# Router logits of a four-stage audio tower: the weight as the stationary operand, four tiles in four column groups, transposed back

## The chip, the core and the metric

The program runs on one core of a Trainium2 chip. A core has five engines that run side by side and meet only at semaphores: TensorE (PE in the rows; PEld is its loading of the stationary operand), VectorE (DVE), ScalarE (ACT), GpSimd (POOL) and SyncE (SP, which here only issues transfers). The metric is the time of one execution in microseconds.

## The reference, cut to what matters

Everything is float32. Five steps follow one another: a pooling of token pairs, a recurrent attention, an MLP, a second attention, and an MLP of eight experts of which each token uses two. The change is in the choice of the two experts:

```python
E, C, F, K = (8, 192, 768, 2)
flat = x.reshape(-1, Cc)                  # 64 x 128 tokens of 192 channels, layer-normed
logits = flat @ router_w.T                # 8 logits for each token
probs = jax.nn.softmax(logits.astype(jnp.float32), axis=-1)
top_w, top_i = jax.lax.top_k(probs, K)
```

## The kernel before

All tokens fit into 16 groups of four tiles, each of 128 tokens. A tower of stages works on them in rounds (`rounds`, `stages`): in round i, group i+1 is pooled (`gn`), group i goes through the first attention (`ga`), i-1 through its end and the first MLP (`gb`), i-2 through keys, queries and the first scores (`gc`), i-3 through the rest of the second attention and the router (`gr`), and on VectorE i-4 through the end of the router (`gs`). Each engine has its own `round_`, a list of calls written by hand, and that list is the order in which the engine works: an engine whose next instruction waits for a semaphore does nothing else. Rounds i = 3 to 18 have a router (16 of them), and the first 14 of these also have an MLP up-projection in the same round; the last two have none. Behind the tower the experts run over gathered rows; the change does not touch that part.

The router stage of one round, on TensorE, is woven into the up-projection of the MLP (`b_mlp_up(gb, m)`, m = 0 to 5, lines 695 and 700; ScalarE's `b_gelu`, line 1063, empties its two PSUM banks, and for m >= 2 `b_mlp_up` waits for the gelu of m-2, `hid_ready`):

- `r_transposes` turns the layer-normed tokens into `hTC` (channels on the partitions). ScalarE copies it from PSUM (`transposed`, line 1057).
- `r_logits` (line 820) holds 128 tokens of `hTC` as the stationary operand and lets 8 columns of the router weight move past: 4 tiles x 2 pieces of the 192 channels. Each float32 matmul is two instructions, so 16 in a round.
- VectorE's `r_pick` (lines 1608 to 1625) takes the two largest logits of each token and writes `picked`, which tells the experts chosen.
- `r_places` (lines 835 to 838) counts on TensorE, with five small bf16 matmuls, which place each token has in its expert's list. It waits for `picked_ready`. The next `b_mlp_up(gb, 4)` stands behind it.
- VectorE's `r_place` makes the places into row numbers, and POOL's `r_scatter` sends the rows out.

ScalarE's weights are loaded by nine transfers that it issues at the start (line 1164), the router's among them.

Of the kernel before, what the change touches and what calls it, by code (L numbers as in the profile page):

```python
# [45 lines left out]
def build_tower(nc, a, out):  # L46
# [34 lines left out]
    with ExitStack() as ctx:  # L81
# [15 lines left out]
        def sg(name, shape, dt=F32):  # L97
            return towers.enter_context(nc.sbuf_tensor(name, shape, dt))
# [26 lines left out]
        w_ao = sg("w_ao", [P, 2, C])  # L125
        gam = sg("gam", [P, 2, HC])
        gamma = sg("gamma", [P, HC])
        w_router = sg("w_router", [P, KC, E])


        xt = sg("xt", [P, G, 2 * C])
# [126 lines left out]
        def ring(depth, name, shape, dt=F32):  # L258
# [18 lines left out]
        first_is = ring(LB, "first_is", [P, ES])  # L277


        names = """tok_in weights_in passed gaps_zeroed ident_ready pool_consts dve_consts  # L280
            x_loaded x_diffed dT_psum dT_ready tok_psum tanh_ready
            a_stats a_rstd a_hn a_hT_psum a_hT xr_ready xk_ready xv_ready r_psum k_psum v_psum
            tanh_r_ready k_ready v_ready
# [4 lines left out]
            res_ready qkv_psum qkv_out qk_stats qk_rstd q_norm k_norm kT_psum kT_ready qT_psum qT_ready  # L288
            scores_psum max_ready exp_ready vpad_ready oT_psum oT_ready aproj_psum hF_ready h_stored
            r_stats r_rstd r_hn r_hT_psum r_hT r_twice  # L290
            logits_psum picked_ready base_ready tokens_ready place_psum gap_ready egap_ready slots_ready scattered
            counts_psum pad_tile_ready pads_ready pads_stored table_ready
            b1_in b1_psum b1_ready b1_stored
            w_high w_low w2_split e_xT_psum x_high x_low e_up_psum e_hid e_hid_low e_down_psum
# [13 lines left out]
        def stand_alone(engine):  # L308

            engine.sem_inc(S["passed"], 1)
# [71 lines left out]
        def chunked(w, ap):  # L384


            return [(w[:, 0], ap[0:P]), (w[:, 1], ap[CL:C])]
# [161 lines left out]
        def _(pe):  # L549
# [141 lines left out]
            def b_mlp_up(g, m):  # L691
                pe.wait_ge(S["b_hT"], g + 1)
                if m >= 2:
                    pe.wait_ge(S["hid_ready"], FM * g + m - 1)
                nc.tensor.matmul(ps[:, 2 + m % 2, :], w_up[:, m % 2, m * P:(m + 1) * P], hTB[:, m % 2, :],  # L695
                                 start=True, stop=False)
                if m % 2:
                    for n in range(2):
                        q = m - 1 + n
                        nc.tensor.matmul(ps[:, 2 + n, :], w_up[rest(n), 1 - n, q * P:(q + 1) * P],  # L700
                                         hTB[rest(n), 1 - n, :], start=False,
                                         stop=True).then_inc(S["up_psum"], 1)
# [110 lines left out]
                                            start=(c == 0), stop=(c == 1))  # L813
                last.then_inc(S["aproj_psum"], 1)

            def r_logits(g):
                pe.wait_ge(S["r_hT"], g + 1)
                for k, rows in enumerate((slice(0, P), rest(0))):
                    for t in range(G):
                        last = nc.tensor.matmul(ps[:, 6, t * E:(t + 1) * E], hTC[rows, k, t * T:(t + 1) * T],  # L820
                                                w_router[rows, k, :], start=(k == 0 and t == 0),
                                                stop=(k == KC - 1 and t == G - 1))
                last.then_inc(S["logits_psum"], 1)

            def r_places(g):

# [15 lines left out]
            def round_(i):  # L842
                gn, ga, gb, gc, gr, _ = stages(i)
                if gr is not None: c_queries(gr, 3, gc)
                if ga is not None: a_k(ga)
                if gr is not None: c_values(gr, 1, gc)
                if gr is not None: c_scores(gr, 3, 0)
                if gr is not None: c_project(gr, 0)
                if gr is not None: c_scores(gr, 3, 1)
                if gr is not None: c_project(gr, 1)  # L850
                if gr is not None: c_values(gr, 2, gc)
                if ga is not None: a_v(ga)
                if gc is not None: c_transposes(gc)
                if gr is not None: c_project(gr, 2)
                if gc is not None: c_qkv(gc, (0, 1))
                if gr is not None: c_values(gr, 3, gc)
                if gn is not None: a_delta(gn)
                if gr is not None: c_project(gr, 3)
                if gc is not None: c_qkv(gc, (2, 3))
                if gb is not None: b_transposes(gb)  # L860
                if gn is not None: a_scores(gn)
                if gb is not None: b_mlp_up(gb, 0)
                if gr is not None: r_transposes(gr, gc)
                if gb is not None: b_mlp_up(gb, 1)
                if gr is not None: r_logits(gr)
                if gb is not None: b_mlp_up(gb, 2)
                if gb is not None: b_mlp_up(gb, 3)
                if gr is not None: r_places(gr)
                if gb is not None: b_mlp_up(gb, 4)
                if gb is not None: b_mlp_up(gb, 5)  # L870
                if gc is not None: c_keys(gc, gr)
                if gb is not None: b_mlp_down(gb, (0,))
                if gb is not None: b_mlp_down(gb, (1,))
                if gc is not None: c_queries(gc, 0)
                if gb is not None: b_mlp_down(gb, (2,))
                if gc is not None: c_scores(gc, 0, 0)
                if gc is not None: c_scores(gc, 0, 1)
                if gb is not None: b_mlp_down(gb, (3,))
                if ga is not None: a_project(ga, gn)
                if gc is not None: c_queries(gc, 1, gb)  # L880
                if gc is not None: c_scores(gc, 1, 0)
                if gn is not None: a_hidden(gn)
                if gc is not None: c_scores(gc, 1, 1)
                if gc is not None: c_queries(gc, 2, gb)
                if gc is not None: c_values(gc, 0, gb)
                if gc is not None: c_scores(gc, 2, 0)
                if gn is not None: a_r(gn)
                if gc is not None: c_scores(gc, 2, 1)
# [68 lines left out]
        def _(act):  # L957
# [136 lines left out]
            def r_twice(g):  # L1094
                act.wait_ge(S["r_hn"], g + 1)
                nc.scalar.activation(hnR_twice, hnR[:, :, CH:C], ACT.Copy).then_inc(S["r_twice"], 1)

            def r_gap(g):
                act.wait_ge(S["gap_ready"], g + 1)
                if not isinstance(g, int) or g > 0:  # L1100
                    act.wait_ge(S["scattered"], 16 * 2 * G * g)
                nc.scalar.activation(rowR[:, :, 0], gap[:, :], ACT.Tanh, scale=-0.5).then_inc(S["egap_ready"], 1)

            def round_(i):
# [41 lines left out]
                if gr is not None: transposed(gr, "r", hTC, 4)  # L1146
                if gb is not None: b_gelu(gb, 0)
                if gb is not None: b_gelu(gb, 1)
                if gr is not None: r_twice(gr)
                if gc is not None: c_k_norm(gc)  # L1150
                if gb is not None: b_gelu(gb, 2)
# [6 lines left out]
                (w_ao[:, 0, :], a["L1_attn_WoT"][0:P, :]),  # L1158
                (w_ao[0:C - P, 1, :], a["L1_attn_WoT"][P:C, :]),
                (w_ao[C - P:C - P + 1, 1, :], row(a["L1_attn_bo"])),  # L1160
                *chunked(w_router, a["L1_ffn_routerT"]),
            ]
            for dst, src in loads:
                act.dma_start(dst, src).then_inc(S["weights_in"], 16)
            assert len(loads) == N_LOADS - SP_LOADS, len(loads)
# [45 lines left out]
        def _(pool):  # L1211
# [5 lines left out]
            pool.sem_inc(S["ident_ready"], 1)  # L1217
            nc.gpsimd.memset(gam[:, :, :], 0.0).then_inc(S["gaps_zeroed"], 1)
            pool.wait_ge(S["gaps_zeroed"], 1)
            init.link(nc.gpsimd.memset(ones_bf[:, :], 1.0))  # L1220

            init.link(nc.gpsimd.affine_select(out=before[:, :], in_=ones_bf[:, :], compare_op=ALU.is_gt, fill=0.0,
# [115 lines left out]
        def _(dve):  # L1338
# [260 lines left out]
            def r_pick(g):  # L1599

                if isinstance(g, int) and g == NG - 2:
                    pad_fill()
                link = route.link
                route.begin(g)
                dve.wait_ge(S["logits_psum"], g + 1)
                stand_alone(dve)
                for t in range(G):
                    last = nc.vector.max(top8[:, t, :], ps[:, 6, t * E:(t + 1) * E])
                link(last, stand_alone)
                for t in range(G):  # L1610
                    last = nc.vector.max_index(top_i[:, t, :], top8[:, t, :], ps[:, 6, t * E:(t + 1) * E])
                link(last)
                nc.vector.tensor_tensor(gap[:, :], top8[:, :, 1], top8[:, :, 0],
                                        ALU.subtract).then_inc(S["gap_ready"], 1)
                if not isinstance(g, int) or g > 0:
                    dve.wait_ge(S["scattered"], 16 * 2 * G * g)
                link(nc.vector.tensor_copy(rowR[:, :, 2:4], top_i[:, :, 0:2]))
                for s in range(2):
                    last = nc.vector.tensor_tensor(
                        hot[:, s, :, :], lane8[:, :, :],  # L1620
                        rowR[:, :, 2 + s:3 + s].to_broadcast([P, G, E]), ALU.is_equal)
                link(last)
                if not isinstance(g, int) or g > 0:
                    dve.wait_ge(S["base_ready"], g)
                nc.vector.tensor_tensor(picked[:, :, :], hot[:, 0, :, :], hot[:, 1, :, :],
                                        ALU.add).then_inc(S["picked_ready"], 1)
# [257 lines left out]
```

## Time and profile before

| | |
|---|---|
| timed runs | 1808.73, 1814.28 and 3801.61 us, median 1814.28 |
| profiled execution | 1804.56 us, its span 1802.4 us |
| TensorE busy | 1587.5 us (88%) |
| VectorE busy | 1350.0 us (75%) |
| ScalarE busy | 1191.8 us (66%) |
| GpSimd busy | 743.2 us (41%) |
| mean granted clock of TensorE | 0.92 of full speed |

Busy shares are means over the whole span; the tower is its first two thirds, and the experts follow. In the page's chain of work that ended last, TensorE has 69% of the span. The granted clock stands in the rows as a share of TensorE's full 2.4 GHz: 1.00 is that level, 0.50 is 1.2 GHz, and a number in between means that a stretch had some of both.

### The profile page before, as it was taken

Reading aid. Unit: us, or ns where it says so; the run is one execution under the profiler, and the core shown is the slowest. Engines: PE = TensorE matmul, PEld = TensorE weight load, DVE = VectorE, ACT = ScalarE, POOL = GpSimd, SP = SyncE. Lnnn points to the kernel's source line nnn. Section 1 sums busy time; section 2 is a strip of 40 time slices with the busy share of each in tenths; the row PEclk is TensorE's granted clock in tenths of the full one; section 3 lists DMA queues with packets and bytes.
Section 4 is the critical chain, followed back from the end, with each engine's and each line's share of the span. In section 5 each row is a group of like instructions: output and inputs, shape, how many; then the busy total and the mean of one; then the engine's idle time right before and its main releaser. Section 6 shows DMA issues by size and latency. Waiting matters only on the chain.

```text
span 1802.4 us, 33505 instructions
## 1 busy us (share of the span) xinstructions
PE 1587.5 (88%) x10793; PEld 1232.4 (68%) x10793; DVE 1350.0 (75%) x2792; ACT 1191.8 (66%) x3269; POOL 743.2 (41%) x743
## 2 busy tenths in 40 slices
PE   3479999999999999999999988764999999999976
PEld 2246666666666676676676565543899999999876
DVE  4767787788778787788787643334999889989996
ACT  1246787787787787787787767544666666666643
POOL 0111232333333333234234122203567777777774
PEclk7789999999899999999998988656999999999998
DMA  4000010111011011011010000344677777677662
GB/s 118 27 27 18 19 51 27 43 51 38 30 50 41 27 50 44 24 50 47 21 54 35 13 34 25 101 147 146 167 182 168 160 162 163 158 165 170 160 156 60
DMA packets 121868, 145.39 MB, mean 81 GB/s; under 512 B 21074, under 2 KB 100419, under 8 KB 121795
## 3 DMA queue, kind: packets, MB, share of 16 engines
q1 hardware_dynamic: 92432, 113.00, 21.0%
q0 software_dynamic: 26592, 29.92, 9.0%
q10 hardware_dynamic: 2770, 1.56, 0.3%
q8 instruction: 38, 0.62, 0.1%
q14 instruction: 36, 0.29, 0.1%
HBM read 92.74 MB, written 46.77 MB: 77 GB/s over the span
## 4 chain that ended last, share of the span: by engine, by line
PE 69%; ACT 9%; DVE 8%; issue 5%; DMA 4%; POOL 3%; SPq 2%; POOLq 0%; DVEq 0%; ACTq 0%
PE ps L926 9%; PE ps L708 7%; PE ps L939 6%; PE ps L783 5%; PE ps L695 5%; PE ps L799 4%; PE ps L594 3%; PE ps L941 3%; PE ps L700 3%; PE ps L553 3%; PE ps L729 3%; PE ps L812 2%; PE ps L741 2%; ACT probs L1083 2%; DMA out<-ey,etoken 2%
## 5 line engine op out<-in xcount | busy, mean ns | idle before, releaser
L1322 POOL DMA_INDIRECT out<-ey,etoken x142 | 251.3, 1769 | 145.0 <-DMA out<-ey,etoken 50.1
L1083 ACT ACTIVATE probs<-ps,nmax 128x128 f32<-128x128 f32 x768 | 272.2, 397 | 24.1 <-DVE nmax L1548 24.0
L939 PE MATMUL ps<-w_hl,h_hi 128*128 128x384 f32 x852 | 253.7, 368 | 11.4 <-DVE ey L1823 11.4
L1195 ACT ACTIVATE h_full<-ps,eb 128x512 f32<-128x512 f32 (+1 forms) x234 | 158.7, 678 | 140.6 <-PE ps L926 140.5
L1548 DVE TENSOR_REDUCE nmax<-ps 128x6 f32<-128x768 f32 x128 | 121.6, 954 | 142.4 <-PE ps L783 142.4
L941 PE MATMUL ps<-w_hl,h_lo 128*128 128x192 f32 x852 | 215.9, 253 | 0.0
L1083 ACT ACTIVATION_READ_ACCUMULATOR probs<-ps,nmax 128x1 f32 x768 | 182.3, 237 | 0.0
L1312 POOL TENSOR_TENSOR w_lo<-w_raw,w_hi 128x1536 fp32r<-128x1536 f32 x39 | 156.1, 4003 | 40.1 <-ACT w_hi L1175 40.1
L939 PEld LDWEIGHTS ps<-w_hl,h_hi 128*128 128x128 f32 x852 | 163.5, 192 | 12.7 <-issue 9.7
L941 PEld LDWEIGHTS ps<-w_hl,h_lo 128*128 128x128 f32 x852 | 166.4, 195 | 0.0
L1783 DVE TENSOR_TENSOR h_lo<-h_full,h_hi 128x512 fp32r<-128x512 f32 (+1 forms) x234 | 150.1, 697 | 15.4 <-ACT h_hi L1196 15.2
L1196 ACT ACTIVATE h_hi<-ps,eb 128x512 fp32r<-128x512 f32 (+1 forms) x234 | 160.0, 684 | 0.0
L1290 POOL DMA_INDIRECT expert_rows_in<-rowR,slot_i x128 | 134.4, 1050 | 43.5 <-issue 41.5
L1246 POOL TENSOR_SCALAR shiftR<-mvR 128x4 f32<-128x4 f32 x16 | 19.9, 1241 | 310.4 <-DVE mvR L1582 310.4
L926 PE MATMUL ps<-x_hl,w_hi 128*128 128x512 f32 (+1 forms) x468 | 138.0, 376 | 10.7 <-DVE x_hl L1790 8.7
L783 PE MATMUL ps<-qT,kT 32*128 32x128 f32 x1536 | 123.6, 316 | 18.9 <-ACT qT L1077 12.3
L708 PE MATMUL ps<-w_down,hid 128*128 128x192 f32 x768 | 135.6, 330 | 1.4 <-ACT hid L1063 1.4
L926 PE MATMUL ps<-x_hl,w_lo 128*128 128x512 f32 (+1 forms) x468 | 136.0, 372 | 0.0
L783 PEld LDWEIGHTS ps<-qT,kT 32*128 32x128 f32 x1536 | 100.8, 210 | 47.7 <-issue 29.6
L708 PEld LDWEIGHTS ps<-w_down,hid 128*128 128x128 f32 x768 | 123.6, 190 | 5.9 <-ACT hid L1063 2.2
L695 PE MATMUL ps<-hTB,w_up 128*128 128x512 f32 x192 | 105.4, 663 | 15.6 <-ACT hid L1063 13.0
L1175 ACT ACTIVATE w_hi<-w_raw 128x1536 fp32r<-128x1536 f32 x39 | 59.0, 1513 | 76.6 <-DMA w_raw<-in_L_ffn_w 76.6
(292 smaller groups left out, 3704.0 us busy)
## 6 DMA issues: line engine op xcount, KB each, us to landing
w_raw<-in_L_ffn_w SPq DMA_DIRECT2D x39, 576.0 KB, 4.9
ex<-expert_rows_in SPq DMA_DIRECT2D x32, 528.0 KB, 5.4
w_raw<-in_L_ffn_w SPq DMA_DIRECT2D x39, 384.0 KB, 5.0
w_raw<-in_L_ffn_w SPq DMA_DIRECT2D x78, 192.0 KB, 5.5
xt<-in_x SPq DMA_DIRECT2D x16, 768.0 KB, 4.6
expert_rows_in<-xt SPq DMA_DIRECT2D x17, 528.0 KB, 7.0
hA_kept<-hA SPq DMA_DIRECT2D x16, 384.0 KB
out<-resC SPq DMA_DIRECT2D x16, 384.0 KB, 2.6
```

The costliest lines, as they stand in the source:

```text
L695: nc.tensor.matmul(ps[:, 2 + m % 2, :], w_up[:, m % 2, m * P:(m + 1) * P], hTB[:, m % 2, :], start=True, stop=False)
L708: last = nc.tensor.matmul(ps[:, 2 + t // 2, (t % 2) * C:(t % 2 + 1) * C], hid[:, m, t * T:(t + 1) * T], w_down[:, m, :], start=(m == 0), s ...
L783: last = nc.tensor.matmul(ps[:, 4 + j, heads], kT[rows, t, heads], qT[rows, t % 2, heads], start=True, stop=True)
L926: last = nc.tensor.matmul(ps[:, m % 4, 0:n_rows], w, x, start=(n == 0), stop=(n == len(terms) - 1))
L939: nc.tensor.matmul(ps[:, 4 + s, 0:2 * C], h_hi[b][:, m, q], w2_hl[b][:, m, :], start=(m == 0), stop=False)
L941: last = nc.tensor.matmul(ps[:, 4 + s, 0:C], h_lo[b][:, m, q], w2_hl[b][:, m, 0:C], start=False, stop=(m == FM - 1))
L1083: last = nc.scalar.activation(probs[:, t % 2, HJ * c + j, :], ps[:, 4 + j, c * P:(c + 1) * P], ACT.Exp, bias=nmax[:, t, j, c:c + 1], accum ...
L1195: nc.scalar.activation(h_full[:, m, 0:n], ps[:, m % 4, 0:n], ACT.Gelu, bias=eb1[u][:, m:m + 1])
L1196: nc.scalar.activation(h_hi[b][:, m, 0:n], ps[:, m % 4, 0:n], ACT.Gelu, bias=eb1[u][:, m:m + 1]).then_inc(S["e_hid"], 1)
L1312: nc.gpsimd.tensor_tensor(w1_lo[b][:, :, :], w1_raw[b][:, :, :], w1_hi[b][:, :, :].bitcast(F32), ALU.subtract).then_inc(S["w_low"], 1)
L1322: nc.gpsimd.indirect_dma_start(total, bass.IndirectOffsetOnAxis(ap=etoken[u][:, s:s + 1], axis=0), ey[b][:, s, :], None, bounds_check=NB * ...
L1783: nc.vector.tensor_tensor(h_lo[b][:, m, 0:n], h_full[:, m, 0:n], h_hi[b][:, m, 0:n].bitcast(F32), ALU.subtract).then_inc(S["e_hid_low"], 1)
```

## The change

The router weight is padded with zeros from 8 to 32 columns and becomes the stationary operand; the 128 tokens of a tile move past it. Each of the four tiles writes its logits, transposed (experts on the partitions), to its own 32 partitions of PSUM, so that the four use four column groups of the array. ScalarE copies the resulting 128 x 128 block to `logitsT` in one instruction, and TensorE transposes it back in one instruction; VectorE reads the logits of a tile from 8 of its 32 columns. On TensorE the transpose back (the new `r_logits`) stands behind `b_mlp_up(gb, 3)`, right ahead of `r_places`. POOL zeroes the weight at the start, and ScalarE's transfers wait for that.

```diff
-        w_router = sg("w_router", [P, KC, E])
+        w_router = sg("w_router", [P, KC, 32])
+        logitsT = sg("logitsT", [P, T])
...
-            def r_logits(g):
+            def r_logits_T(g):
                 pe.wait_ge(S["r_hT"], g + 1)
                 for k, rows in enumerate((slice(0, P), rest(0))):
                     for t in range(G):
-                        last = nc.tensor.matmul(ps[:, 6, t * E:(t + 1) * E], hTC[rows, k, t * T:(t + 1) * T],
-                                                w_router[rows, k, :], start=(k == 0 and t == 0),
-                                                stop=(k == KC - 1 and t == G - 1))
-                last.then_inc(S["logits_psum"], 1)
+                        last = nc.tensor.matmul(ps[32 * t:32 * t + 32, 6, 0:T], w_router[rows, k, :],
+                                                hTC[rows, k, t * T:(t + 1) * T], start=(k == 0), stop=(k == KC - 1))
+                last.then_inc(S["logitsT_psum"], 1)
+
+            def r_logits(g):
+                pe.wait_ge(S["logitsT_ready"], g + 1)
+                nc.tensor.transpose(ps[:, 6, T:2 * T], logitsT[:, :], ident[:, :]).then_inc(S["logits_psum"], 1)
...
                 if gb is not None: b_mlp_up(gb, 1)
-                if gr is not None: r_logits(gr)
+                if gr is not None: r_logits_T(gr)
                 if gb is not None: b_mlp_up(gb, 2)
                 if gb is not None: b_mlp_up(gb, 3)
+                if gr is not None: r_logits(gr)
                 if gr is not None: r_places(gr)
...
+            def r_logits(g):
+                act.wait_ge(S["logitsT_psum"], g + 1)
+                nc.scalar.activation(logitsT[:, :], ps[:, 6, 0:T], ACT.Copy).then_inc(S["logitsT_ready"], 1)
...
                 if gb is not None: b_gelu(gb, 1)
+                if gr is not None: r_logits(gr)
                 if gr is not None: r_twice(gr)
...
-                *chunked(w_router, a["L1_ffn_routerT"]),
+                *chunked(w_router[:, :, 0:E], a["L1_ffn_routerT"]),
             ]
+            act.wait_ge(S["router_zeroed"], 1)
...
             pool.wait_ge(S["gaps_zeroed"], 1)
+            nc.gpsimd.memset(w_router[:, :, :], 0.0).then_inc(S["router_zeroed"], 1)
...
+                logits = [ps[:, 6, T + 32 * t:T + 32 * t + E] for t in range(G)]
                 for t in range(G):
-                    last = nc.vector.max(top8[:, t, :], ps[:, 6, t * E:(t + 1) * E])
+                    last = nc.vector.max(top8[:, t, :], logits[t])
```

TensorE's list in one round, before, from the second half of the up-projection's first pair to its third pair; `hTB` and `w_up` are the MLP's operands, and `picked`, `before` and `run_bf` those of `r_places`:

```order
L700 MATMUL ps<-hTB,w_up 128x512 x2
L820 MATMUL ps<-w_router,hTC 128x8 x8
L695 MATMUL ps<-hTB,w_up 128x512 x2
L700 MATMUL ps<-hTB,w_up 128x512 x2
L835 MATMUL ps<-picked,before 128x32
L836 MATMUL ps<-run_bf,ones_bf 128x32
```

The same place of TensorE's list in the changed kernel (lines are numbered one to four higher there):

```order
L701 MATMUL ps<-hTB,w_up 128x512 x2
L821 MATMUL ps<-hTC,w_router 32x128 x8
L696 MATMUL ps<-hTB,w_up 128x512 x2
L701 MATMUL ps<-hTB,w_up 128x512 x2
L827 MATMUL ps<-ident,logitsT 128x128
L839 MATMUL ps<-picked,before 128x32
L840 MATMUL ps<-run_bf,ones_bf 128x32
```

The logits are now complete behind L827, with nothing of the up-projection between them and L839; before, the four rows of the second pair (two matmuls each of L695 and L700) stood between L820 and L835.

ScalarE's list at the same place in the changed kernel; `hid` is the gelu's output, `kpad` the normed keys:

```order
L1062 ACTIVATE hTC<-ps 128x1024
L1068 ACT_TABLE_LOAD
L1068 ACTIVATE hid<-ps,b_up 128x512 x2
L1105 ACTIVATE logitsT<-ps 128x128
L1101 ACTIVATE rowR<-rowR 128x4x64
L968 ACTIVATE kpad<-qk,shift_qk,rstd_qk 128x12x16 x4
L1068 ACTIVATE hid<-ps,b_up 128x512 x2
```

L1105 is the one row that is new there; the gelus of m = 0 and 1 stand ahead of it and those of m = 2 and 3 behind.

## Rows read from the trace of the kernel before

**Rows 1.** The page's head: span, and busy time (share) and instructions of an engine.

```profile
span 1802.4 us, 33505 instructions
PE 1587.5 (88%) x10793; PEld 1232.4 (68%) x10793; DVE 1350.0 (75%) x2792; ACT 1191.8 (66%) x3269; POOL 743.2 (41%) x743
```

**Rows 2.** Chain of work that ended last, 754 to 775 us: start, us, what.

```profile
757.39 1.97 PE ps L820 x16
...
766.15 1.46 PE ps L741 x12
```

**Rows 3.** Timeline of TensorE: start, us, instruction, count [idle before <-releaser].

```profile
757.32 2.04 PE L820 MATMUL ps<-w_router,hTC 128*128 128x8 f32 x16
759.29 1.98 PE L695 MATMUL ps<-hTB,w_up 128*128 128x512 f32 x4
761.21 1.13 PE L700 MATMUL ps<-hTB,w_up 64*128 64x512 f32 x4
762.27 0.19 PE L835 MATMUL ps<-picked,before 128*128 128x32 bf16 x1
...
763.11 1.98 PE L695 MATMUL ps<-hTB,w_up 128*128 128x512 f32 x4 [0.56 <-ACT hid L1063]
...
771.51 0.49 PE L741 MATMUL ps<-ident,qpad 128*128 128x128 f32 x3
```

**Rows 4.** Timeline of VectorE in the same round.

```profile
759.51 0.39 DVE L1608 MAX8 top<-ps 128x8 f32<-128x8 f32 x4 [0.53 <-PE ps L820]
...
761.39 0.19 DVE L1625 TENSOR_TENSOR picked<-hot 128x32 bf16<-128x32 f32 x1
...
768.13 1.92 DVE L1540 TENSOR_TENSOR kT<-ps,gamma 128x384 f32<-128x384 f32 x4
```

**Rows 5.** Timeline of ScalarE in the same round.

```profile
757.84 1.26 ACT L1063 ACTIVATE hid<-ps,b_up 128x512 f32<-128x512 f32 x2
759.00 0.41 ACT L1096 ACTIVATE rowR<-rowR 128x256 f32<-128x256 f32 x1
...
762.37 1.27 ACT L1063 ACTIVATE hid<-ps,b_up 128x512 f32<-128x512 f32 x2 [1.21 <-PE ps L700]
```

**Rows 6.** Chain of work, the matmuls of attention's values at either clock.

```profile
660.88 1.00 PE ps L799 x24
...
1174.75 1.92 PE ps L799 x24
```

**Rows 7.** Instructions of a line: count, ns of one (min/median/max), first and last start, form.

```profile
L741 PE MATMUL ps<-ident,kpad x192: 272/273/476, 166.4 to 1161.5; 128*128 128x128 f32 x192
...
L1090 ACT ACTIVATE oT<-ps x64: 277/312/345, 196.6 to 1196.4; 128x128 f32<-128x128 f32 x64
```

**Rows 8.** Chain of work, the logits of the last two groups.

```profile
1151.07 3.69 PE ps L820 x16
...
1207.28 3.69 PE ps L820 x16
```

**Rows 9.** Stretches of 7 us: length, busy us (instructions) by engine, granted clock, DMA.

```profile
490.00:497.00 7.00, 7.00 (x28) 3.37 (x24) 5.34 (x20) 4.42 (x8) 0.38 (x2) 0.76 0.00 0
556.00:563.00 7.00, 6.44 (x35) 3.40 (x31) 6.11 (x24) 5.78 (x12) 0.43 (x2) 1.00 0.00 0
```

**Rows 10.** Timeline of TensorE where the logits of four rounds begin (stretches cut there).

```profile
490.60 0.61 PE L820 MATMUL ps<-w_router,hTC 128*128 128x8 f32 x4
...
556.66 0.50 PE L820 MATMUL ps<-w_router,hTC 128*128 128x8 f32 x3
...
623.99 2.04 PE L820 MATMUL ps<-w_router,hTC 128*128 128x8 f32 x16
...
688.35 1.82 PE L820 MATMUL ps<-w_router,hTC 128*128 128x8 f32 x14
```

**Rows 11.** Timeline of the first 10 us: POOL and ScalarE.

```profile
0.78 0.20 POOL L1214 MEMSET ident<- 128x128 f32 x1 [0.29 <-POOLq L1848]
...
9.66 1.02 ACT L1007 ACTIVATE wkv<-ps 128x1024 f32<-128x1024 f32 x1 [2.04 <-PE ps L553]
```

More of the change, by code:

```diff
@@ L277, in build_tower @@
         first_is = ring(LB, "first_is", [P, ES])
-        names = """tok_in weights_in passed gaps_zeroed ident_ready pool_consts dve_consts
+        names = """tok_in weights_in passed gaps_zeroed router_zeroed ident_ready pool_consts dve_consts
             x_loaded x_diffed dT_psum dT_ready tok_psum tanh_ready
@@ L290, in build_tower @@
             r_stats r_rstd r_hn r_hT_psum r_hT r_twice
-            logits_psum picked_ready base_ready tokens_ready place_psum gap_ready egap_ready slots_ready scattered
+            logitsT_psum logitsT_ready logits_psum picked_ready base_ready tokens_ready place_psum gap_ready egap_ready slots_ready scattered
             counts_psum pad_tile_ready pads_ready pads_stored table_ready
@@ L1606, in r_pick @@
                 stand_alone(dve)
+                logits = [ps[:, 6, T + 32 * t:T + 32 * t + E] for t in range(G)]
                 for t in range(G):
-                    last = nc.vector.max(top8[:, t, :], ps[:, 6, t * E:(t + 1) * E])
+                    last = nc.vector.max(top8[:, t, :], logits[t])
                 link(last, stand_alone)
                 for t in range(G):
-                    last = nc.vector.max_index(top_i[:, t, :], top8[:, t, :], ps[:, 6, t * E:(t + 1) * E])
+                    last = nc.vector.max_index(top_i[:, t, :], top8[:, t, :], logits[t])
                 link(last)
```

## The prediction

> **What bounds the kernel now.** I read the page's head first, then the chain of work that ended last, then the three engines' timelines in one round. TensorE is busy for 88% of the span [rows 1], but a share says nothing on one stage, so the chain decides: in the up-projection stage it stays on TensorE, and the 16 instructions of the logits are in it with 1.97 us, between two halves of the up-projection [rows 2]. TensorE works through that stage without a gap, except for 0.56 us ahead of `b_mlp_up(4)`, where it waits for a gelu [rows 3].
>
> Does a delay of TensorE here lengthen the round? The trace has the experiment. The round that begins with the logits at 623.99 us lasts 64.36 us (next start 688.35). The round from 490.60 to 556.66 lasts 66.06 [rows 10]; its one difference that I see is that the granted clock fell to 1.2 GHz right behind the logits (mean 0.76 in that 7 us stretch, 1.00 in the round after) [rows 9]. So 1.70 us lost on TensorE in this stage lengthened the round by the whole 1.70: nothing later absorbed it. What the change does to the start of `b_mlp_up(4)` is therefore counted in full, once for each of the 14 rounds that have an up-projection.
>
> **The change, step by step, in the round whose logits begin at 757.32.**
>
> *The matmuls.* Sixteen instructions with 128 moving columns and a stationary operand of 32 columns, in four column groups, are not in this kernel for the router, but the values of the attention (line 799) are the same shape: 24 in 1.00 us, 0.042 each [rows 6]. So 16 take 0.67 us instead of 1.97, and TensorE is through at 757.99. The other bound, if the groups did not overlap, is the transposes' pace, 12 in 1.46 us or 0.122 each [rows 2], that is 1.95 us. I take 0.042, as the nearest row.
>
> *The wait that takes part of this back.* `b_mlp_up(2)` needs the bank that the first gelu empties. That gelu starts at 757.84 [rows 5], and where TensorE waited for a gelu it went on 0.74 us after the gelu's start (762.37 to 763.11) [rows 5, 3]. So `b_mlp_up(2)` starts at 758.58, not at 757.99: of the 1.30 us saved, 0.71 are left (759.29 before). Parts 2 and 3 take 759.29 to 762.27, 2.98 us [rows 3], and end at 761.56.
>
> *The wait that is new.* Before, VectorE began its pick at 759.51 and finished `picked` at 761.39 + 0.19 = 761.58 [rows 4], while TensorE was still in parts 2 and 3 until 762.27; `r_places` found it ready. Now the logits are complete only behind part 3. The transpose takes 0.27 us alone [rows 7], to 761.83; VectorE starts 0.15 us later, as it did behind the old logits (759.36 to 759.51) [rows 3, 4], at 761.98. Its pick takes the same 2.07 us, to 764.05. TensorE goes on 0.06 us later (a gelu's end at 763.05 to 763.11) [rows 5, 3], at 764.11, and the five little matmuls of `r_places` cost at most the 0.19 of the first [rows 3]. `b_mlp_up(4)` starts at 764.30 instead of 763.11: **1.19 us later**. Behind this wait stand, on TensorE, the rest of the up-projection, the keys and the down-projection, so everything of the round.
>
> *What is late next.* ScalarE's copy of 128 x 128 from PSUM is 0.31 us [rows 7], at about 759.00, when the logits have long been done and while ScalarE has 1.21 us free before the third gelu [rows 5]; without that cover it would add its 0.31. The third gelu now follows part 3 at 761.66 and ends well before 764.30, so the old 0.56 wait is inside the new one. VectorE sits idle until 761.98 instead of 759.51, and is late behind it by 2.47 us at most: its four key products would start at 770.60 instead of 768.13 and end at 772.52 [rows 4]. TensorE needs them at its query transposes, 771.51 before [rows 3] and 772.70 now. That fits, by 0.18 at worst, and by more since VectorE had waits of its own in between.
>
> *The last two groups* have no up-projection, and the old logits, at the low clock, take 3.69 us each on the chain [rows 8]. Now: 16 at 1.92/24 = 0.080 [rows 6], 1.28; copy 0.31; transpose at most 0.476 [rows 7]; two handovers, about 0.16 (0.10 from 762.27 to 762.37, and the 0.06 above) [rows 3, 5]. That is 2.23, and saves 1.46 each: 2.9 us.
>
> *The start.* The zeroing of 64 columns is no longer than the 0.20 us of 128 columns of `ident` [rows 11]. ScalarE's transfers go out perhaps 1.3 us later, behind POOL's first memsets; ScalarE waited 2.04 us before its first copy anyway [rows 11]. I count nothing; without that slack it would be 1.3 us once.
>
> *The clock.* In 5 of the 14 up-projection stages the clock falls to 1.2 GHz where the logits end, as in the first of [rows 9]; each costs about the 1.70 above. The thin stretch there (1.97 us of 8-column matmuls) goes, and a new one comes: from 761.56 to 764.30, 2.74 us with one transpose and five little matmuls. An estimate: falls in proportion, 5 x 2.74/1.97 = 7, two more, 3.4 us. The bounds are none (8.5 us less than now) and all 14 (9 more, 15.3 us).
>
> [...]
>
> **The sum.** 14 x 1.19 = 16.7, less 2.9, plus 3.4: 17.2 us longer. The profiled execution took 1804.56 us (span 1802.4 [rows 1]), 4 to 10 below the two timed runs that lie close together, 1808.73 and 1814.28; the median shown is the upper of these. I add the sum to their middle, 1811.5: 1829 us. On the profiled execution it would be 1822.
>
> **The rivals.**
>
> *A, not slower: the delay is absorbed.* If the waits that TensorE has later in the round do not move with it, the 1.19 us costs nothing, and 2.9 less than before remains: 1809 us. It decides if those waits are set by ScalarE or VectorE alone and are 1.19 us in all. Against it stands the round that took the whole 1.70 us; for it, only that there the pick itself was not late.
>
> *B, the clock is kept better.* The 8-column matmuls go, and the transpose does not let the clock fall: 16.7 - 2.9 - 8.5 = 5.3 longer, 1817 us. For it: 32 x 128 matmuls instead of 8 columns; against it, the wait is longer than the thin stretch.
>
> *C, the clock falls in every round* behind the new wait: 16.7 - 2.9 + 15.3 = 29.1 longer, 1841 us. For it, the longer wait; against it, that the fall now comes in only 5 of 14. [...]
>
> *D, the column groups do not overlap* and the matmuls take 1.95 us: part 2 starts at 759.27, so 1.88 a round or 26.3; the last two groups, with 16 at 0.244 (twice the pace at half the clock) or 3.90 in place of 1.28, then cost 1.16 more each instead of saving; with 3.4 for the clock, 32 longer, 1844 us. Against it, the pace of line 799.
>
> **How the numbers follow.** The forecast has 50%, with its own range 1818 to 1836; C 17%, B 15%, A 8%, D 5%, and 5% for what I have not seen, more of it above than below. The range 1810 to 1844 leaves out A, half of D and the unseen, and some of the base's own spread. Two per cent, about what a measurement of this kernel can tell from no change, is 36 us: over 1848 is slower, under 1775 faster. No case gets below 1805, and D and C together come near 1855: slower 6%, faster 1%, same 93%.
>
> **What would show it.** In the profile after: the 16 matmuls in about 0.7 us; an idle of about 0.6 us ahead of part 2, put down to the gelu; VectorE's idle ahead of the pick grown from 0.53 to about 3 us; an idle on TensorE of about 2.2 us ahead of the first matmul of `r_places`, released by `picked`; rounds of 65.5 us where the clock holds. I am wrong if `r_places` does not wait, if rounds stay at 64.4 although it does, or if the clock changes in more than two or three rounds either way.

## The result

| | before | after |
|---|---|---|
| timed, median of 7 | 1811.47 us | 1830.37 us |
| profiled execution | 1804.56 us | 1825.14 us |
| its span | 1802.4 us | 1823.0 us |

The ratio after to before is 1.0103, with a 95% interval of 1.0075 to 1.0132: 1% slower, which a bound of 2% calls the same and the interval does not. The prediction was 1829 us, in a range of 1810 to 1844. One of the seven runs of before (3801.61 us) is far off and left out of the ratio.

The page's head of after, to be read against [rows 1]:

```profile
span 1823.0 us, 33554 instructions
PE 1577.6 (87%) x10809; PEld 1213.6 (67%) x10809; DVE 1348.9 (74%) x2792; ACT 1194.7 (66%) x3285; POOL 744.1 (41%) x744
```

TensorE is busy for 9.9 us less, and the span is 20.6 us longer: TensorE does less work and waits more. The timeline of TensorE in a router stage at the full clock shows where (columns as in [rows 3]):

```profile
763.89 0.78 PE L821 MATMUL ps<-hTC,w_router 128*32 128x128 f32 x16
765.16 1.98 PE L696 MATMUL ps<-hTB,w_up 128*128 128x512 f32 x4 [0.48 <-ACT hid L1068]
767.07 1.13 PE L701 MATMUL ps<-hTB,w_up 64*128 64x512 f32 x4
768.13 0.33 PE L827 MATMUL ps<-ident,logitsT 128*128 128x128 f32 x1
770.73 0.19 PE L839 MATMUL ps<-picked,before 128*128 128x32 bf16 x1 [2.27 <-DVE picked L1638]
...
770.87 1.96 PE L696 MATMUL ps<-hTB,w_up 128*128 128x512 f32 x4
```

The logits take 0.78 us instead of 2.04, the next half of the up-projection waits 0.48 us for its gelu, and ahead of `r_places` (L839) TensorE stands still for 2.27 us until VectorE has written `picked`. From the start of the logits to `b_mlp_up(4)` it is 6.98 us; before it was 5.79 [rows 3]. The difference is the 1.19 us of the forecast. VectorE in the same stage, to be read against [rows 4]:

```profile
768.61 0.39 DVE L1621 MAX8 top<-ps 128x8 f32<-128x8 f32 x4 [3.05 <-PE ps L827]
...
770.48 0.19 DVE L1638 TENSOR_TENSOR picked<-hot 128x32 bf16<-128x32 f32 x1
...
776.55 1.92 DVE L1552 TENSOR_TENSOR kT<-ps,gamma 128x384 f32<-128x384 f32 x4
```

Its idle ahead of the pick grew from 0.53 to 3.05 us, and the pick takes the same time. The list of who waited for whom, in total over the span (us, times, longest), puts the wait at the head of TensorE's waits, with all 16 routers in it:

```profile
PE ps L839 <- DVE picked L1638: 36.3, 16, 2.3
...
DVE top L1621 <- PE ps L827: 62.4, 16, 9.8
```

The next start of the logits before 763.89 is this one; the round between them lasts 65.52 us, against 64.36 before [rows 10], where the clock holds in both:

```profile
698.37 0.78 PE L821 MATMUL ps<-hTC,w_router 128*32 128x128 f32 x16
```

The last two groups, on the chain of work, answer to [rows 8]:

```profile
1168.54 1.28 PE ps L821 x16
1169.84 0.29 ACT logitsT L1105
1170.17 0.49 PE ps L827
1170.80 0.40 DVE top L1621 x4
```

There the 16 old matmuls of 3.69 us have become 1.28 + 0.29 + 0.49 with short handovers, and VectorE starts 2.26 us after the first matmul instead of 3.83 (1151.07 to 1154.90 before). In the first of the two groups the gain does not last: to the next start of the logits it is 56.25 us, before 56.21. There the granted clock rose in the last 16 us of that stretch before (mean 0.61), and in this profile it stayed at 0.50 throughout.

Of the 20.6 us between the two profiles, 15.6 lie between the first logits and the last `r_places` (988.4 and 1004.0 us), 0.4 ahead of it, and 4.7 behind it, in the part that the change does not touch (589.1 and 593.8 us). The experiments say what these last ones are.

### The profile page after: what moved, and what is told of

It reads as the page before. It is cut to its first block, busy times and chain, and to the rows that moved or that the text cites. A ratio compares the mean times of both kernels' runs of the same rounds, so it can differ in the third digit from the quotient of the medians.

```text
span 1823.0 us, 33554 instructions
## 1 busy us (share of the span) xinstructions
PE 1577.6 (87%) x10809; PEld 1213.6 (67%) x10809; DVE 1348.9 (74%) x2792; ACT 1194.7 (66%) x3285; POOL 744.1 (41%) x744
## 4 chain that ended last, share of the span: by engine, by line
PE 67%; DVE 10%; ACT 10%; issue 6%; DMA 2%; POOL 2%; SPq 1%; POOLq 0%; DVEq 0%; ACTq 0%
PE ps L931 9%; PE ps L944 7%; PE ps L709 7%; PE ps L784 5%; PE ps L800 4%; PE ps L696 4%; PE ps L595 3%; PE ps L946 3%; PE ps L554 3%; PE ps L730 3%; PE ps L813 3%; PE ps L742 2%; PE ps L701 2%; ACT probs L1088 2%; PE ps L601 2%
## 5 line engine op out<-in xcount | busy, mean ns | idle before, releaser
L696 PE MATMUL ps<-hTB,w_up 128*128 128x512 f32 x192 | 100.6, 636 | 14.2 <-ACT hid L1068 11.5
L1258 POOL TENSOR_SCALAR shiftA<-mvA 128x4 f32<-128x4 f32 x16 | 4.9, 305 | 254.0 <-DVE mvA L1414 254.0
```

## The experiments

Two theories stood against each other. **W**: the loss is the wait of `r_places`, because the pick, which lay beside half of the up-projection, now lies in the open. **K**: the loss is something else that the change brought, the new matmuls, the transpose, the copy or the clock, wherever they stand. All times are medians of an experiment's runs, beside runs of the kernel before on the same chip (1808.36 us for e0 to e3, 1806.24 for e4 to e6). The ratios, with their intervals, are an estimate of their own and differ from the quotient of the two medians by up to 0.3%. A clean round is one in which the clock stays at its full level.

**e1: the transpose back one call earlier.**

```diff
                 if gb is not None: b_mlp_up(gb, 2)
-                if gb is not None: b_mlp_up(gb, 3)
                 if gr is not None: r_logits(gr)
+                if gb is not None: b_mlp_up(gb, 3)
                 if gr is not None: r_places(gr)
```

> The changed kernel with one call moved: the transpose back stands between b_mlp_up(2) and b_mlp_up(3), so that b_mlp_up(3) (about 2 us of matmuls) runs while VectorE picks. Theory W (the loss is the wait of r_places for the pick, 1.19 us in each of 14 rounds): picked is ready about 0.5 us after TensorE reaches r_places, b_mlp_up(4) starts by its gelu about 0.55 us earlier than in the kernel before, 14 x 0.55 = 7.7 us and 3.1 us of the last two groups gained: about 1800 us, ratio to before 0.994; the idle of VectorE ahead of the pick about 1 us. Rival K (the loss comes from what the new matmuls, the transpose, the copy or the clock cost, wherever the transpose stands): 1820 to 1830 us, ratio 1.005 to 1.010.

Measured: 1782.21 us against 1808.36, ratio 0.9881 (0.9835 to 0.9927). This is faster than both kernels, with the same instructions as the changed one. TensorE's timeline:

```profile
680.08 1.13 PE L696 MATMUL ps<-hTB,w_up 128*128 128x512 f32 x2 [0.48 <-ACT hid L1068]
681.04 0.27 PE L827 MATMUL ps<-ident,logitsT 128*128 128x128 f32 x1
681.15 1.02 PE L696 MATMUL ps<-hTB,w_up 128*128 128x512 f32 x2
682.10 1.13 PE L701 MATMUL ps<-hTB,w_up 64*128 64x512 f32 x4
683.59 0.19 PE L839 MATMUL ps<-picked,before 128*128 128x32 bf16 x1 [0.36 <-DVE picked L1638]
...
684.00 1.98 PE L696 MATMUL ps<-hTB,w_up 128*128 128x512 f32 x4
```

The wait of 2.27 us is down to 0.36, since 2 us of matmuls (681.15 to 683.23) lie beside the pick. The logits began at 678.81, so `b_mlp_up(4)` comes 5.19 us behind them, 0.60 less than before; the clean round, 63.76 us, is shorter by the same 0.60. W holds and K falls: the same instructions, with one call in another place, have a clean round that is 1.76 us shorter than the changed kernel's 65.52. But 14 x 0.60 and 3.1 us of the last groups are 11.5 us, and 26 were gained; the rest is the clock, below.

**e2: the old logits, late.** The kernel before, with only the place of the call changed.

```diff
-                if gr is not None: r_logits(gr)
                 if gb is not None: b_mlp_up(gb, 2)
                 if gb is not None: b_mlp_up(gb, 3)
+                if gr is not None: r_logits(gr)
                 if gr is not None: r_places(gr)
```

> The kernel before with one call moved: the old 16 matmuls of the logits stand behind b_mlp_up(3), right ahead of r_places; nothing of the new matmuls, copy or transpose. Theory W: b_mlp_up(2) waits 1.26 us for its gelu, the logits end 1.97 us behind b_mlp_up(3) and the pick's 2.07 us follows in the open: b_mlp_up(4) starts about 2.95 us later than before in each of 14 rounds, 41 us, and the last two groups are as before: about 1853 us, ratio 1.023. Rival K: about as before, ratio 1.00 to 1.005, since nothing that it blames is in this kernel. If the clock answers to thin stretches of TensorE, this one, over 4 us long, has a fall in nearly each up-projection stage (5 of 14 before), and the time is up to 15 us higher.

Measured: 1877.87 us, ratio 1.0369 (1.0337 to 1.0402). Nothing of the new matmuls is in this kernel, and the loss is there, larger. Its stage:

```profile
730.80 1.13 PE L700 MATMUL ps<-hTB,w_up 64*128 64x512 f32 x4
733.12 1.98 PE L695 MATMUL ps<-hTB,w_up 128*128 128x512 f32 x4 [1.20 <-ACT hid L1063]
...
736.09 2.04 PE L820 MATMUL ps<-w_router,hTC 128*128 128x8 f32 x16
740.41 0.21 PE L835 MATMUL ps<-picked,before 128*128 128x32 bf16 x1 [2.27 <-DVE picked L1625]
...
740.56 3.45 PE L695 MATMUL ps<-hTB,w_up 128*128 128x512 f32 x4
```

The wait is the same 2.27 us as in the changed kernel. The direction is W's; the size was missed by 25 us. The last row shows why: the first four instructions of `b_mlp_up(4)` and (5) take 3.45 us instead of 1.98, most of it at half the clock. In this kernel the clock falls in all 14 up-projection stages, and also in each of the first 12 stages of the scores, later in the round. I had counted the first as a possibility and the second not at all. The round is 71.68 us. From the last four instructions of `b_mlp_up(1)` (730.80) to the start of `b_mlp_up(4)` it is 9.76 us. Before, it was 6.85 (756.26 to 763.11 [rows 3]):

```profile
756.26 1.13 PE L700 MATMUL ps<-hTB,w_up 64*128 64x512 f32 x4
```

So the place costs 2.91 us, close to the 2.95 expected; 64.36 + 2.91 leaves 4.4 us for the two falls, about 1.5 and 2.9.

**e3: the places one call later**, the transpose where the change put it.

```diff
                 if gr is not None: r_logits(gr)
-                if gr is not None: r_places(gr)
                 if gb is not None: b_mlp_up(gb, 4)
+                if gr is not None: r_places(gr)
                 if gb is not None: b_mlp_up(gb, 5)
```

> The changed kernel with r_places moved behind b_mlp_up(4): the transpose back stays where it is, and b_mlp_up(4) runs while VectorE picks. Theory W: b_mlp_up(4) starts by its gelu about 0.7 us earlier than before, r_places then still waits about 0.7 us for picked, and b_mlp_up(5) starts about 0.23 us later than before: 14 x 0.23 = 3.2 us lost and 3.1 us of the last two groups gained, about 1811 us, ratio 1.000. Rival K: 1825 to 1830 us as in the changed kernel, ratio 1.01.

Measured: 1798.85 us, ratio 0.9941 (0.9917 to 0.9966). A second way to cover the pick makes the clean round 64.92 us, 0.60 shorter than the changed kernel's, W again; but it is still 0.56 longer than before, where 0.23 was expected. Up to `b_mlp_up(5)` the expectation holds (columns as in [rows 3]; the logits begin at 752.95):

```profile
758.03 1.12 PE L696 MATMUL ps<-hTB,w_up 128*128 128x512 f32 x2 [0.51 <-ACT hid L1068]
759.79 0.19 PE L839 MATMUL ps<-picked,before 128*128 128x32 bf16 x1 [0.64 <-DVE picked L1638]
...
759.93 1.10 PE L696 MATMUL ps<-hTB,w_up 128*128 128x512 f32 x2
...
762.14 1.53 PE L742 MATMUL ps<-ident,kpad 128*128 128x128 f32 x12
...
767.68 0.52 PE L742 MATMUL ps<-ident,qpad 128*128 128x128 f32 x3
```

`b_mlp_up(4)` starts 5.08 us behind the logits, 0.71 earlier than before, `r_places` waits 0.64, and `b_mlp_up(5)` starts 6.98 behind, about 0.24 later than before (half of the 1.91 us from 763.11 on [rows 3] puts it at 6.74 there). The rest is lost behind it: the key transposes start 9.19 us behind the logits, before 8.76, and the query transposes 14.73, before 14.19. What loses it was not looked into. 14 x 0.56 less 3.1 would be 4.7 us slower than before; it was 9.5 faster, again by the clock.

**e4 and e5: a longer pick in either kernel.** Eight more MAX8 on the same logits, into a tile that nobody reads (a diff for the changed kernel; the kernel before has the same).

```diff
+                for n in range(2 * G):
+                    t = n % G
+                    nc.vector.max(spare[:, n, :], logits[t])
                 for t in range(G):
                     last = nc.vector.max(top8[:, t, :], logits[t])
```

> The changed kernel with eight more MAX8 instructions (their result unused) ahead of the four of the pick, about 0.1 us each, so that VectorE's pick is 0.8 us longer. Theory W (the pick lies in the open, and TensorE stands still until it ends): each of the 16 routers costs 0.8 us more, 12.8 us, about 1841 us; clean rounds 66.35 us instead of 65.55; TensorE's idle ahead of r_places 3.1 us. Rival A (TensorE's delay in this stage is absorbed later in the round): under 2 us more, about 1830 us.

> The kernel before with the same eight MAX8 instructions ahead of its pick. Theory W (there the pick lies beside b_mlp_up(2) and (3), with 0.63 us to spare at r_places and 0.5 us more until the gelu lets b_mlp_up(4) start): nothing in the 14 rounds, 1.6 us in the last two groups, ratio 1.001; clean rounds still 64.36 us. If VectorE's own time counted instead of the open wait: 12.8 us, ratio 1.007, as in the changed kernel.

Measured: in the changed kernel 1842.76 us against 1806.24, ratio 1.0191 (1.0158 to 1.0225), where the unaltered changed kernel has 1.0103 and, in e0 below, 1.0088. In the kernel before 1809.66 us, ratio 1.0016 (0.9995 to 1.0037). The first row is of the one, the second and third of the other:

```profile
926.33 0.19 PE L840 MATMUL ps<-picked,before 128*128 128x32 bf16 x1 [2.85 <-DVE picked L1642]
```

```profile
762.56 0.19 PE L836 MATMUL ps<-picked,before 128*128 128x32 bf16 x1
763.39 1.98 PE L696 MATMUL ps<-hTB,w_up 128*128 128x512 f32 x4 [0.56 <-ACT hid L1064]
```

The eight instructions took 0.6 us, not 0.8. After the change TensorE stands still for all of it (2.85 us instead of 2.27); before the change `r_places` finds `picked` ready and the only wait is the old 0.56 for the gelu. The pick costs time in the one kernel and none in the other: that is W, and it denies rival A of the prediction too. 16 x 0.6 is 9.6 us. By the ratios e4 lies 16 to 19 us behind the changed kernel; the other 6 to 9 go with more falls of the clock, 8 in the up-projection stages, and were not divided further.

**e6: a round as long as the changed kernel's, without its wait.** In e1, the 16 matmuls done five times over.

```diff
-                for k, rows in enumerate((slice(0, P), rest(0))):
+                for k, rows in [(0, slice(0, P)), (1, rest(0))] * 5:
```

> The kernel of e1 with the 16 matmuls of the transposed logits done five times over (the same result each time): 64 more of 0.04 us, 2.56 us of dense work, of which 0.49 falls into the wait for the gelu. The clean round should be 63.76 + 2.07 = 65.8 us, about that of the changed kernel (65.55), but without its open wait. The last two groups cost 5 us more each at the low clock. F1 (falls of the clock in the first 14 rounds come with the thin stretches of TensorE): as few as in e1 (4, none in the up-projection stage), 1782 + 29 + 10 = 1821 us. F2 (they come with the length of the round, which sets where each stage meets the clock's own rhythm): as many as in the changed kernel, about 40 us more at half the clock and so 20 us longer, 1841 us.

Measured: 1836.46 us against 1806.24, ratio 1.0168 (1.0135 to 1.0202); the clean round is 66.03 us. The time lies nearer F2, and the places of the falls divide the question: none in the up-projection stage, which is F1's, and 8 in the first 12 stages of the scores, where e1 had 3 by the same count, which is F2's.

**e0: the changed kernel once more.**

> The changed kernel once more, on this chip, for the comparison and for the part behind the tower, which the change does not touch: in the two profiles so far the time from the last group's r_places to the end was 589.1 us before and 593.8 us after. If that is chance, this run and the others of this job scatter around these values by some us; if it belongs to the change, this run has it again and e2 has not. Time about 1830 us, ratio 1.010.

Measured: 1826.31 us, ratio 1.0088 (1.0059 to 1.0118). The part behind the last `r_places` took 589.8 us here and 593.8 in the first profile of the same kernel; the nine profiles lie between 587.8 and 593.8, the kernel before at 589.1, e2 at 593.2, e5 at 592.3. The two last have the old logits and nothing of the change, so the 4.7 us there are chance and no work of the change.

**The clock in all nine profiles.** The granted clock was read in two stretches of each round, stage by stage: the 14 us from the start of the logits, and 24 to 50 us behind it, where the scores of the second attention are (in the last two of the 14 rounds it fell in every kernel, so the first 12 are counted).

The last column is the time from the first start of the logits to the 13th, less 12 clean rounds: near enough what the clock took from the first 12 rounds.

| kernel | clean round, us | falls in 14 up-projection stages | falls in 12 stages of the scores | 12 rounds above clean, us |
|---|---|---|---|---|
| before | 64.36 | 5 | 6 | 25.6 |
| after, and e0 | 65.52 | 3 and 6 | 7 and 6 | 25.9 and 24.6 |
| e1 | 63.76 | 0 | 3 | 8.1 |
| e2 | none (71.68 nearly all) | 14 | 12 | |
| e3 | 64.92 | 0 | 2 | 5.5 |
| e4 | none (least 67.56) | 8 | 7 | |
| e5 | 64.36 | 5 | 4 | 20.0 |
| e6 | 66.03 | 0 | 8 | 28.1 |

Most falls in the up-projection stage cost 1.4 to 1.7 us (66.92 - 65.52 after; 66.06 - 64.36 before), and most in the scores 2.9 (68.46 - 65.52); some are longer, with 2.8 (68.28 - 65.52) and 3.7 (68.08 - 64.36 before). Four of the stretches counted, the first three of after and the last of e1 (columns as in [rows 9], the granted clock third from the end):

```profile
563.10:577.10 14.00, 11.25 (x59) 5.33 (x58) 10.35 (x39) 8.70 (x19) 0.87 (x3) 0.88 0.00 0
630.10:644.10 14.00, 11.24 (x51) 4.55 (x50) 9.65 (x38) 7.36 (x16) 0.93 (x3) 0.76 0.02 1
856.30:882.30 26.00, 24.16 (x214) 16.48 (x215) 17.97 (x36) 20.65 (x100) 12.30 (x17) 0.87 0.15 57
```

```profile
678.80:692.80 14.00, 13.02 (x80) 8.19 (x79) 12.37 (x42) 10.82 (x23) 2.81 (x6) 1.00 0.14 41
```

The kernels with the thin stretch of 8-column matmuls or with the open wait of over 2 us are those that fall in the up-projection stage; e1, e3 and e6, which have neither, do not. Before, the fall begins right behind the logits, 2 us from their start; in the changed kernel 6.2 to 8.4 us from it, in the wait (4.5 to 6.8) or behind it. The falls in the scores, in code that no experiment altered, are not explained by that. One whole-stretch row of before and of e1 each, from the first logits to those of the 14th round (columns as in [rows 9]):

```profile
224.85:1088.29 863.44, 812.87 (x6107) 574.70 (x6105) 651.93 (x1631) 671.67 (x2193) 288.37 (x438) 0.95 0.11 38
```

```profile
224.08:1061.74 837.66, 781.49 (x6120) 546.32 (x6118) 650.86 (x1631) 673.85 (x2206) 288.12 (x438) 0.98 0.11 39
```

The mean granted clock is 0.95 and 0.98; after it is 0.95 as well. How much of e1's gain is its own is therefore open in size: 11.5 us are worked out from clean rounds, and the other 15 hang on how the falls come out (in its profile, the fastest of its executions, 17.5 us less in the first 12 rounds than before). Its six executions had 1774.12, 1777.24, 1780.28, 1784.15, 1794.65 and 1803.74 us at mean clocks of 0.934, 0.931, 0.932, 0.929, 0.926 and 0.915 over the span; the median is of all six, and the last is left out of the ratio.

## Why the prediction was right, point by point

- **The matmuls**: 0.67 us were forecast and 0.78 measured, the last one's own length included. By starts it is 0.042 again: at the low clock the chain has 1.28, the very number forecast. The column groups do overlap, and rival D falls.
- **The gelu**: `b_mlp_up(2)` was put 1.26 us behind the start of the logits (757.32 to 758.58); it came at 1.27.
- **The new wait**: the transpose was put at 4.24 and came at 4.24; VectorE's start at 4.66, and came at 4.72 (the transpose takes 0.33 us, not 0.27); the end of the pick at 6.73, and came at 6.78; `b_mlp_up(4)` at 6.98, and came at 6.98. The clean round grew by 1.16 (65.52 - 64.36), so the delay of 1.19 passes on all but in full, as the half-clock round of before had shown; e4 confirms it with a longer wait.
- **What is late next**: the key products start 12.66 us behind the logits, earlier than the bound of 13.28, and end at 778.47, ahead of TensorE's query transposes:

```profile
779.25 0.49 PE L742 MATMUL ps<-ident,qpad 128*128 128x128 f32 x3
```

- **ScalarE's copy** is 0.28 us, beside a slack that stays (0.34 us of 1.21). The third gelu starts at 768.23, long before `b_mlp_up(4)`:

```profile
765.57 0.28 ACT L1105 ACTIVATE logitsT<-ps 128x128 f32<-128x128 f32 x1
...
768.23 1.26 ACT L1068 ACTIVATE hid<-ps,b_up 128x512 f32<-128x512 f32 x2 [0.34 <-PE ps L701]
```

- **The last two groups** gained 1.57 us each up to the pick, where 1.46 was forecast: VectorE starts 2.26 instead of 3.83 us behind the first matmul. Only one of the two gains is left in the profile's total, since in the round between them (56.25 us against 56.21) the lower clock took the other back. The forecast put the clock there at one level.
- **The start** costs nothing. The first of the three channel products of the attention begins at 35.02 us, and before at 35.48:

```profile
35.02 2.04 PE L595 MATMUL ps<-wkv,w_r 128*128 128x256 f32 x4 [9.51 <-DVE wkv L1445]
```

  The first logits start 0.4 us later in this profile. In the nine profiles they start between 223.4 and 234.4 us, before at 224.9 and e2, with the same start, at 234.4, so that is chance.

- **The clock** is the step that does not stand. Two more falls in the up-projection stage were forecast, 7 for 5. There were 3 in one profile and 6 in the other. In the first 12 rounds the clock took 25.9 and 24.6 us in the two profiles of after and 25.6 before, so the term of 3.4 us measured about nothing, and that it is so small is luck. Its reasoning, falls in proportion to the length of the thin stretch, took only one stage into account, and e1, e2 and e3 show that the falls of another stage, 30 us later, change as well when only a call in this stage is moved. Had I forecast e1 or e2, the term would have been wrong by 15 to 25 us, as my expectations of them were.
- **The rivals**: A (absorbed) is refuted by e4 and by the clean rounds. B was half right: where the 8-column matmuls are gone and the pick is covered (e1, e3, e6) no up-projection stage falls; in the changed kernel the wait brings falls of its own. C, a fall in every round, came true in e2 alone, whose thin stretch is the longest (2.04 us of 8-column matmuls and the 2.27 us wait).
- **The base**: 1811.5 was taken, and 1811.47 is the median of the seven runs. Of the 20.6 us between the profiles 15.6 lie in the change's stages, where 17.2 were forecast, and 4.7 are chance behind them. The 15.6 are 14 x 1.16, less 1.57 once, and under 1 us for the clock. The timed medians differ by 18.9. That 1829 comes so near to 1830.37 is therefore in part luck; the 1.19 us a round are not.

## What to carry to other kernels

A result that is computed faster but handed over later loses: the price of a step is where its consumer's answer is needed next, so ask what work lies beside the consumer (here 2 us of matmuls beside VectorE's pick) before the step is moved past it. In a hand-written order one call's place was worth 1.76 us of a clean round between the changed kernel and e1, more than the 1.30 us by which the matmuls were forecast to be faster. When rounds repeat on TensorE, compare clean rounds first and count the stretches at the low clock apart; a difference in median mixes both.

## What the runs showed of the hardware that was not expected

The falls of the clock in one stage depend on what happens elsewhere in the round. In e2 every round of the first 12 lost the clock in both stages, and the first 11 repeated at 71.65 to 71.69 us; in e1 most rounds repeated at 63.76 us with no fall at all. In e6 the scores fell in two rounds of every three, and the rounds repeated in threes, 69.8, 69.0 and 66.0 us. Code that is unchanged ran at 1.2 GHz for part of its stage in 2 to 12 of 12 rounds, by what else stood in the round. Whether the length of the round does this, and why, the runs do not tell, since each experiment altered a place and a length together, and the falls do not follow the order of the lengths: e3, with a longer clean round than before, has fewer. The same kernel differs from run to run too, by 3 falls in 14 between after and e0.

Sixteen float32 matmuls of 8 columns kept TensorE at 0.12 us each and yet the clock fell right behind them in 5 of 14 stages; sixteen of 128 columns on 32 stationary columns, at 0.042 us each, had no fall right behind them.
